# Last stage of a graph network with layer norms: ScalarE makes only the root of the variance, and VectorE's Newton step reads the variance from the statistics

**Profiler page.** The page is one execution under the profiler, slowest core; times in us unless marked ns, Lnnn a source line. Parts: engine busy times, 40 slices in busy tenths (PEclk is TensorE's granted clock), DMA queues, the critical chain, the costliest instruction groups (busy, mean ns, idle before and its releaser), DMA issues. The chain is left out here.

```text
span 5377.6 us, 84319 instructions
## 1 busy us (share of the span) xinstructions
PE 4010.2 (75%) x26830; PEld 2976.2 (55%) x26830; DVE 3798.5 (71%) x6291; ACT 3021.6 (56%) x5248; POOL 2525.8 (47%) x1586
## 2 busy tenths in 40 slices
PE   8133327887999999999999999976766555555553
PEld 6122224444677777777777777755655555455553
DVE  4111108998677777777777777766655489999998
ACT  1000003443566666666666666644443389999999
POOL 7167770000566666666666666657777600000000
PEclk9666669999999999999999999988888777777776
DMA  9955559997455555555555555546666589999997
GB/s 397 425 133 86 85 75 370 410 410 309 169 211 211 211 208 207 208 207 210 209 207 207 207 207 207 209 173 118 118 131 154 120 316 393 397 394 396 398 394 268
DMA packets 342642, 1312.66 MB, mean 244 GB/s; under 512 B 46066, under 2 KB 98034, under 8 KB 267194
## 3 DMA queue, kind: packets, MB, share of 16 engines
q1 hardware_dynamic: 198358, 873.99, 42.6%
q0 software_dynamic: 98752, 230.92, 18.5%
q10 hardware_dynamic: 45428, 206.53, 9.5%
HBM read 821.77 MB, written 489.49 MB: 244 GB/s over the span
## 5 line engine op out<-in xcount | busy, mean ns | idle before, releaser
L779 DVE TENSOR_TENSOR tl<-tf,th 128x512 f16<-128x512 f32 (+1 forms) x784 | 1053.8, 1399 | 267.6 <-ACT th L734 267.6
L824 POOL TENSOR_TENSOR usum<-usum,ub 128x1024 f32<-128x1024 f32 x196 | 643.7, 3284 | 668.3 <-DVE ub L792 668.2
L705 PE MATMUL pc<-w2h,th 128*128 128x256 f16 x3136 | 854.8, 273 | 1.4 <-DVE ub L792 1.4
L707 PE MATMUL pc<-w2h,tl 128*128 128x256 f16 x3136 | 854.8, 273 | 0.0
L706 PE MATMUL pc<-w2l,th 128*128 128x256 f16 x3136 | 854.8, 273 | 0.0
L1250 PE MATMUL wr<-ident,wt 128*128 128x128 f32 x1568 | 316.5, 368 | 440.7 <-ACT wt L1274 440.6
L746 ACT ACTIVATE sq<-ub 128x1024 f32<-128x1024 f32 x196 | 207.2, 1057 | 777.2 <-DVE ub L792 777.2
L731 ACT ACTIVATE tf<-pt,bias,scale 128x512 f32<-128x512 f32 (+1 forms) x784 | 612.8, 782 | 9.8 <-PE pt L695 9.7
L734 ACT ACTIVATE th<-pt,bias,scale 128x512 f16<-128x512 f32 (+1 forms) x784 | 617.2, 787 | 0.0
L397 PE MATMUL comb<-rows_x,sel 128*128 128x256 f32 x980 | 278.9, 451 | 445.7 <-DMA rows_x<-in_x,gsrc 288.0
L827 POOL TENSOR_TENSOR qsum<-qsum,sq 128x1024 f32<-128x1024 f32 x196 | 548.4, 2798 | 0.0
(11 more groups left out here) (181 smaller groups left out, 9652.1 us busy)
## 6 DMA issues: line engine op xcount, KB each, us to landing
agg<-zrows SPq DMA_DIRECT2D x198, 1024.0 KB, 12.1
xb<-in_x SPq DMA_DIRECT2D x195, 512.0 KB, 9.5
ab<-agg SPq DMA_DIRECT2D x195, 512.0 KB, 8.8
xc<-in_x SPq DMA_DIRECT2D x195, 512.0 KB, 4.8
ac<-agg SPq DMA_DIRECT2D x195, 512.0 KB, 5.7
ubuf<-ub ACTq DMA_DIRECT2D x195, 512.0 KB, 5.0
un<-ubuf SPq DMA_DIRECT2D x97, 1024.0 KB, 9.3
xn<-in_x SPq DMA_DIRECT2D x97, 1024.0 KB, 7.4
```

The costliest lines, as they stand in the source:

```text
L705: nc.tensor.matmul(o, th[s][:, k, c], w2h[:, k, :], start=(k == 0), stop=False)
L707: last = nc.tensor.matmul(o, tl[s][:, k, c], w2h[:, k, :], start=False, stop=(k == KH - 1))
L779: nc.vector.tensor_tensor(tl[s][:, m, 0:n], tf[:, m, 0:n], th[s][:, m, 0:n], ALU.subtract).then_inc(tl_ready, 1)
L824: nc.gpsimd.tensor_tensor(usum[0:P], usum[0:P], ub[s][0:P], ALU.add).then_inc(usum_done, 1)
```

**Starting point.**

- median of 3 runs: 5387.19 us (5386.38 to 5387.28)
- the profiled execution, its own time: 5379.26 us
- its span in the trace: 5377.6 us
- TensorE busy over the span: 75%
- VectorE busy over the span: 71%
- ScalarE busy over the span: 56%
- GpSimd busy over the span: 47%
- mean DMA rate over the span: 244 GB/s

**Reference program.**

```python
def _layernorm(x, axis=-1, eps=1e-05):
    m = jnp.mean(x, axis=axis, keepdims=True)
    v = jnp.var(x, axis=axis, keepdims=True)
    return (x - m) / jnp.sqrt(v + eps)

# inside _L0_gnn_ref: the product before the second batch norm is conv_out
out = jax.nn.relu(_batchnorm(conv_out + h, g2, bt2))
...
x = _layernorm(x + _L0_gnn_ref(x, ...), axis=-1)
x = _layernorm(x + _L1_gnn_ref(x, L1_gnn_W, src, dst, edge_weight), axis=-1)
```

**Patch.** ScalarE's `deviation` made two small tiles from the statistics `m2` (256 times the variance): variance + eps, and its square root. Now it makes the root alone. VectorE's `second` took (variance + eps) times r by a tensor_tensor; it now takes (m2 + 256 eps) times r by a scalar_tensor_tensor straight from the statistics, and `third` divides by 256 in its constant. The counts of VectorE's instructions and all waits stay as they are.

```diff
-        esd = sb("esd", [128, 2, 2, 2, EG], f32, ph)
+        esd = sb("esd", [128, 2, 2, EG], f32, ph)
...
                     m2 = est[0:P, j, s % 2].rearrange("p q (e c) -> p (q e) c", c=3)[:, :, 2]
-                    nc.scalar.activation(esd[0:P, j, s % 2, 1, :], m2, ACT.Identity, bias=epsc[0:P, :], scale=1.0 / D)
-                    nc.scalar.activation(esd[0:P, j, s % 2, 0, :], m2, ACT.Sqrt, bias=epsc[0:P, :], scale=1.0 / D).then_inc(e_sd[j], 1)
+                    nc.scalar.activation(esd[0:P, j, s % 2, :], m2, ACT.Sqrt, bias=epsc[0:P, :], scale=1.0 / D).then_inc(e_sd[j], 1)
...
-                    means = est[0:P, j, s % 2].rearrange("p q (e c) -> p (q e) c", c=3)[:, :, 1]
+                    rows = est[0:P, j, s % 2].rearrange("p q (e c) -> p (q e) c", c=3)
+                    means, m2 = rows[:, :, 1], rows[:, :, 2]
...
-                        nc.vector.reciprocal(r, esd[0:P, j, s % 2, 0, :]).then_inc(e_c[j], 1)
+                        nc.vector.reciprocal(r, esd[0:P, j, s % 2, :]).then_inc(e_c[j], 1)
...
-                        nc.vector.tensor_tensor(t, esd[0:P, j, s % 2, 1, :], r, ALU.mult).then_inc(e_c[j], 1)
+                        nc.vector.scalar_tensor_tensor(out=t, in0=m2, scalar=D * EPS, in1=r,
+                                                       op0=ALU.add, op1=ALU.mult).then_inc(e_c[j], 1)
...
-                        nc.vector.scalar_tensor_tensor(out=t, in0=t, scalar=-0.5, in1=r,
+                        nc.vector.scalar_tensor_tensor(out=t, in0=t, scalar=-0.5 / D, in1=r,
                                                        op0=ALU.mult, op1=ALU.mult).then_inc(e_c[j], 1)
```

**After the run.** The kernel now needs 0.65% less time.

| | before | after |
|---|---|---|
| median time | 5387.12 us (5386.38 to 5387.28, 4 runs) | 5354.36 us (5352.57 to 5354.81, 4 runs) |
| ratio of the fast runs, as recorded | | 0.9935, 95% interval 0.9923 to 0.9948 |
| span of the profiled execution | 5377.6 us | 5352.8 us |

The account below looks back on a forecast made before the run. Last-stage floors were ScalarE 10.18, transfers 10.23 and VectorE 10.26 us a step; about 10.30 us was expected, saving 0.27 us over 97 full steps, 26 us, from 5387 to 5361 us, range 5349 to 5383.

Parts of the forecast that it names:

- ScalarE's queue set the pace before, and the removed activation is the whole gain: Last stage: ScalarE, busy 200.00 of 200 us, gets back 0.39 us of each 10.57 us step, giving a floor of 10.18 us.
- VectorE pays nothing: VectorE's replaced instruction: tensor_tensor of 154 ns becomes scalar_tensor_tensor, its neighbour takes 150 ns; nothing it waits for is added.
- VectorE stands close behind and takes over: Last stage: VectorE idles 0.31 us a step, so its floor is about 10.26 us, reached before ScalarE's whole saving is spent.
- The transfers take over at 410 GB/s: Last stage: four 1 MiB transfers a step take 10.23 us at 410 GB/s, limiting the step before ScalarE's whole saving is spent.
- The outcome that was feared: Last stage: transfers can't exceed 395 GB/s, loads come late, time stays at 5387 us or slightly above; no separate chance given.
- 26 us forecast: Last stage: 0.27 us saved a step over 97 full steps; the end of the stage gives under 1 us.
- three engines that alternate: Last stage: the step lands at about 10.30 us, a little over the highest floor, as three engines alternate in setting the pace.

**Why the prediction was right, and where its sizes were off.**

**ScalarE's queue set the pace before, and the removed activation is the whole gain: right.** In the last stage ScalarE was busy 200.00 of 200 us. The activation that was taken out has a record of 307 ns, but its successor starts 0.19 to 0.20 us after it, and twice that, 0.39 us, is what a step could give back. An ordinary step (1,024 rows, with nothing held up) went from 10.57 to 10.19 us. With that one activation put back and everything on VectorE left in its new form, the kernel took 0.9998 of the time of before (0.9989 to 1.0008). This is the main cause of the 32.8 us, and the run shows it. The Trainium skill, in ScalarE: Activation LUTs, section "What ACT_TABLE_LOAD costs", gives about 280 ns plus 0.833 ns for each element to an activation whose bias comes from a tile, and an overlap of about 93 ns between neighbours; by that, an estimate for eight elements is a record of 287 ns, with the next start 194 ns after its own. The trace agrees, with 287 ns as the shortest record (the median before is 302) and 0.19 to 0.20 us between the starts.

**VectorE pays nothing: right.** The scalar_tensor_tensor that reads the statistics directly takes 154 ns, the tensor_tensor before it took 154 ns.

**VectorE stands close behind and takes over: right, but its floor was put 0.07 us too high.** It was put at 10.26 us a step, the step less VectorE's idle time of 0.31 us. With its waits nearly gone its ordinary step is 10.19 us, and ScalarE's second layer norm then starts within 0.05 us of the end of VectorE's last small instruction in every ordinary step. Part of the reason is that idle time shows less than a wait costs: where VectorE waited 0.36 us for the transposes, its two additions started 1.68 us apart, against 1.23 us without a wait, so it lost 0.45 us. That VectorE takes over is shown: with a further 0.40 us a step taken off ScalarE (one of its eight scalings left out) the ratio was 0.9934 against 0.9935 and the last stage 4.3 us shorter, of 39 possible; VectorE was busy 747.49 of 750 us, and ScalarE waited for it in 74 steps. With about 0.8 us a step taken off VectorE alone, the ratio was again 0.9934 and the stage 3.0 us shorter. Only both cuts together moved it clearly, to 0.9882 and by 29.0 us. After the change the two engines stand within 0.02 us of each other: ordinary steps are 10.19 us with VectorE full, and 10.17 with it relieved.

**The transfers take over at 410 GB/s: wrong.** They had been given a floor of 10.23 us a step, since an earlier stage showed 410 GB/s at a busy share of 1.03, and this was called the best of any full stretch. With both engines lightened, the last stage ran at 419 GB/s over 750 us, one transfer in four a store, and steps of 9.77 us stand in it, 429 GB/s. So they did not hold the changed kernel, whose 409 GB/s is simply 4.19 MB in each 10.26 us. The outcome that was feared, transfers that cannot go beyond 395 GB/s, did not come about either. The kernel before had already shown more than 410, in another early stretch (the columns are busy us of PE, PEld, DVE, ACT and POOL, then granted clock, DMA share, GB/s):

```profile
140.00:260.00 120.00, 19.78 (x84) 15.57 (x82) 12.73 (x54) 2.02 (x2) 12.50 (x13) 0.60 1.01 426
```

The Trainium skill, in DMA: Bandwidth & Descriptors, section "Where 436 GB/s comes from", puts the ceiling of the fabric at 435 GB/s. No stretch of 100 us or more shown here goes beyond it; single windows of 2 us read up to 446 GB/s in the kernel before, so windows as short as that do not measure a ceiling.

**The granted clock of TensorE was left out of the sum.** It does not carry the gain, but it sets how far the mean step lies above the ordinary one. In each step eight transposes, which VectorE waits for, take 1.09 or 1.10 us at 2.4 GHz and 1.97 us at 1.2 GHz. All steps that begin between 4500 and 5250 us, by the time of that group (in two kernels it lay between the two levels in a few more steps, which had the ordinary length):

| kernel | at 1.09 or 1.10 us | step, us | at 1.94 or 1.97 us | step, us | mean step |
|---|---|---|---|---|---|
| before | 26 of 69 | 10.56 to 10.58 | 36 of 69 | 10.57 to 10.74 | 10.61 |
| changed | 65 of 72 | 10.17 to 10.20 | 7 of 72 | 10.66 to 10.70 | 10.24 |
| changed, one scaling left out | 0 of 73 | | 73 of 73 | 10.18 to 10.30 | 10.24 |
| changed, VectorE's statistics cut short | 38 of 72 | 10.16 to 10.18 | 34 of 72 | 10.30 to 10.34 | 10.24 |
| changed, both | 23 of 75 | 9.76 to 9.79 | 45 of 75 | 9.89 to 10.34 | 9.98 |

Steps in which the clock was full in both kernels fell from 10.57 to 10.19 us, so the gain of 0.38 us is not the clock's. It did rise over the stage, from 0.72 to 0.80. The long steps that are left in the changed kernel, about one in ten, are those in which it was low. Why it is granted as it is, and what the mean would be at another clock, no run shows: none held the clock fixed.

**The size: 26 us forecast, 32.8 us measured.** The saving per step was put at 0.27 us and is 0.35 us in the steady part. Two terms share that. First, the step of before was read as 10.57 us, the distance of neighbours in the timeline. The 151 passes in 800 us that were cited for it make 10.60, and the two ends of 82.5 steps make 10.62. Second, the step after was put at 10.30 us: VectorE's floor of 10.26 and 0.04 us for three engines that alternate. It came out at 10.26, but not for that reason: it is an ordinary step of 10.19 us, and 0.07 us on the mean of 4400 to 5280 us from steps in which ScalarE is held, nearly all with the slow clock. That the forecast came within 0.04 us here is partly luck, since a floor that was too high and a term that was left out nearly cancelled. Over the whole stage, with its start and end, 33.0 us were saved, 0.34 us for each of 97 full steps.

**What to carry to other kernels.**

On a queue that is full, an instruction is worth the distance from its start to its neighbour's, 0.20 us here and not its record of 0.3 us. A scale and an offset that one engine made for another could here be folded into the constants of the engine that uses them, at no price (154 ns before and after). Take the step's length from the two ends of some 80 steps and not from two neighbours: the difference, 0.05 us, was a seventh of the gain. Then ask what the steps above the ordinary one have in common; here it was one group of transposes at the slow clock, which a mean clock or a mean length of a transpose does not show. And before more work is taken off the engine that is full, look at the idle time of the next one: VectorE's was 6.4 us in 200 before and 1.4 after, and the next 0.40 us a step taken off ScalarE brought 4.3 us of a possible 39.

**What was not expected of the hardware.**

The busy share of the DMA engines says nothing here of the room that they have: it was 1.00 at 395 GB/s, 1.00 at 410 and 1.01 at 419 GB/s, in the same stage with the same transfers. What told more was that no compute engine is shown waiting for a load at any of these rates.

A short hold does not appear as idle time of an engine whose instructions overlap: 1.45 us from the start of a pair of relus to the next instruction, where 1.32 us is the ordinary distance, stood beside an idle time of 0.0. A hold of 0.37 us (1.70 us where 1.33 is ordinary) showed as 0.27.

TensorE was busy little more than half of the time and idle before each group of transposes back, and still its clock decided which steps were long: in the changed kernel, eight transposes that took 0.87 us more made a step 0.49 us longer.
